# Attention with a spiking gate: the squares of a head as rows of the score product, and tokens transposed by a DMA

**Profile.** How to read it: one execution, slowest core, us unless ns; L and a number is a source line. 1 busy time by engine, 2 the same in 40 slices (tenths; PEclk the granted TensorE clock), 3 DMA queues, 4 the chain that set the end, 5 groups by cost and what they waited for, 6 DMA issues and landing times.

```text
span 2478.1 us, 67896 instructions
## 1 busy us (share of the span) xinstructions
PE 2409.4 (97%) x25556; PEld 1007.1 (41%) x25556; DVE 1525.2 (62%) x2579; ACT 1998.7 (81%) x2123; POOL 728.3 (29%) x681
## 2 busy tenths in 40 slices
PE   6999999999999999999999999999999999999996
PEld 2434344443444434344343444434444343443343
DVE  7356665566555676565666655665566765656664
ACT  3878888888888888888888888888888888888785
POOL 5123322233322233222333222333222332223420
PEclk8999999999999999999999999999999999999999
DMA  5021120201203011030211202112020110302100
GB/s 144 11 61 45 37 86 19 75 32 53 69 19 88 33 46 61 27 96 19 58 48 39 84 19 74 32 56 68 18 88 35 46 61 26 97 19 59 65 19 27
DMA packets 61645, 127.60 MB, mean 51 GB/s; under 512 B 15889, under 2 KB 17170, under 8 KB 58898
## 3 DMA queue, kind: packets, MB, share of 16 engines
q1 hardware_dynamic: 61042, 122.86, 15.9%
q10 hardware_dynamic: 288, 0.39, 0.1%
HBM read 89.11 MB, written 34.08 MB: 50 GB/s over the span
## 4 chain that ended last, share of the span: by engine, by line
PE 94%; DVE 2%; ACT 2%; issue 1%; DMA 0%; ACTq 0%; SPq 0%; POOL 0%; DVEq 0%; POOLq 0%
PE acc L668 39%; PE scores L695 22%; PE aux L581 14%; PE aux L572 13%; PE aux L587 2%; PE aux L563 2%; ACT e L868 2%; PE aux L637 2%; PE aux L649 1%; DMA q_scratch<-q_lo 0%; DVE cnt L996 0%; DMA const<-consts 0%; DVE h_t L984 0%; DVE acc_t L1030 0%; DVE r L978 0%
## 5 line engine op out<-in xcount | busy, mean ns | idle before, releaser
L868 ACT ACTIVATE e<-scores 128x1024 f32<-128x1024 f32 x2048 | 1956.7, 1025 | 427.5 <-PE scores L695 424.7
L668 PE MATMUL acc<-e,v_ones 128*32 128x512 f32 (+1 forms) x10240 | 1015.5, 514 | 7.3 <-issue 4.1
L695 PE MATMUL scores<-query_stack,key_stack 49*128 49x512 f16 x4096 | 693.0, 382 | 20.4 <-ACT e L868 16.1
L1244 POOL TENSOR_TENSOR r_squared<-r 128x512 f32<-128x512 f32 x256 | 268.6, 1049 | 902.3 <-DVE r L978 883.8
L668 PEld LDWEIGHTS acc<-e,v_ones 128*32 128x32 f32 x10240 | 267.5, 109 | 476.8 <-issue 356.7
L572 PE MATMUL aux<-xn_t,w_fc 64*128 64x512 f16 x3024 | 452.2, 377 | 2.7 <-DVE y_sb L959 1.8
L581 PE MATMUL aux<-w_proj,h_t 64*128 64x256 f16 x6144 | 436.0, 269 | 0.0
L695 PEld LDWEIGHTS scores<-query_stack,key_stack 49*128 49x128 f16 x4096 | 157.9, 94 | 593.6 <-ACT e L868 513.4
L581 PEld LDWEIGHTS aux<-w_proj,h_t 64*128 64x128 f16 x6144 | 333.3, 94 | 98.9
L1247 POOL TENSOR_TENSOR h_t<-r_squared,h_t 128x512 f16<-128x512 f32 x256 | 308.9, 1207 | 37.3 <-POOL r_squared L1244 1.7
L1009 DVE STREAM_TRANSPOSE acc_t<-acc 128x512 f32<-128x512 f32 x128 | 91.4, 714 | 309.4 <-PE acc L668 307.2
(11 more groups left out here) (74 smaller groups left out, 1064.6 us busy)
## 6 DMA issues: line engine op xcount, KB each, us to landing
key_stack<-q_scratch SPq DMA_DIRECT2D x381, 64.0 KB
query_stack<-q_scratch SPq DMA_DIRECT2D x381, 64.0 KB
x_tok<-x SPq DMA_DIRECT2D x16, 1024.0 KB, 4.9
x_out<-x SPq DMA_DIRECT2D x32, 512.0 KB, 3.8
out<-x_out SPq DMA_DIRECT2D x31, 512.0 KB, 2.7
q_scratch<-q_hi SPq DMA_DIRECT2D x32, 256.0 KB
q_scratch<-q_lo SPq DMA_DIRECT2D x32, 256.0 KB
query_stack<-c_scratch SPq DMA_DIRECT2D x128, 4.0 KB
```

Source lines behind the costliest of these rows:

```text
L668: ins = nc.tensor.matmul(acc[STRIP * n:STRIP * (n + 1), cols], v_ones[:, j, G * g + n, :], e[:, tile, n % 2, cols], start=j == 0 and low = ...
L695: return nc.tensor.matmul(bank, key_stack[base:base + 49, at, j * P:(j + 1) * P], query_stack[base:base + 49, at, half * HALF:(half + 1) * ...
L868: nc.scalar.activation(e[:, tile % NE, :, :], scores[tile % 2][:, :, :], ACT.Exp, scale=4.0 if exact else SCORE_SCALE).then_inc(s.exp_done, 1)
L1244: nc.gpsimd.tensor_tensor(r_squared[:, :], tile, tile, ALU.mult).then_inc(s.rsq_set, 1)
```

**Starting point.**

- time before: 2479.93 us, median of 3 runs (2478.24 to 2480.42)
- span of the profiled execution: 2478.1 us
- TensorE (PE): 2409.4 us busy, 97%
- VectorE (DVE): 1525.2 us, 62%
- ScalarE (ACT): 1998.7 us, 81%
- GpSimd (POOL): 728.3 us, 29%
- DMA: 127.60 MB, mean 51 GB/s

**Computes.**

```python
xn = _layernorm(x, axis=-1)
# s: attention
xh = xn.reshape(B, N, NUM_HEADS, DIM_HEAD)
q = jnp.einsum('bnhd,hed->bnhe', xh, Wq)
scores = jnp.einsum('bnhe,bmhe->bhnm', q, q) / NORM          # NORM = DIM_HEAD ** -0.5
attn = jax.nn.softmax(scores, axis=-1)
res = jnp.einsum('bhnm,bmhe->bnhe', attn, q)
s = res.reshape(B, N, D) @ Wp.T + bp
# g: silu of the mean spike count of y over five steps
h = jnp.square(jax.nn.relu(jnp.einsum('bsd,fd->bsf', xn, W_fc)))
y = jnp.einsum('bsf,df->bsd', h, W_proj)
...
return x + s * g
```

**Change tried.** The squares of q are now rows of the score product itself. GpSimd squares q and scales the squares into a third part beside the high and low part; a stack has 64 rows for a head in place of 49, with 16 rows of a constant on the side of the keys against the 16 squares on the side of the queries. The product that summed the squares, its PSUM bank, its row in DRAM and its loads go. The constant shift of the scores moves into the bias of the exponential. The check of the ranges now looks at the sums of the softmax, and is closed behind the last batch.

For every batch but the first, VectorE splits the normalised tokens into high and low fp16 parts in SBUF, and one transposing DMA writes both parts as features by tokens; TensorE's transposes and the splits from PSUM go. The first batch keeps them. The order of the groups is now by features first (chunk), then by halves of the tokens, and the parts of q of a chunk are stored as soon as that chunk is done.

```diff
-ROWS = 64 + 49
+ROWS = 64 + 64
-TWO_CROW = 0x6C006C00
-CROW = 4096.0
+TWO_SQUARES = 0x74007400
+SQUARES = 16384.0
-PREP = [(XT, k) for k in range(4)] + [(Q, k) for k in range(4)] + [(C, k) for k in range(2)]
+PREP = [(kind, 2 * chunk + half) for chunk in range(KD) for kind in (XT, Q) for half in range(NH)]
-PLAIN = [(XT, 2, 0, 0), (XT, 3, 1, 0), (Q, 0, 1, -1), (Q, 1, 3, 0), (Q, 2, 3, -1), (Q, 3, 5, 0), (C, 0, 5, -1), (C, 1, 7, 0)]
+PLAIN = [(XT, 2, 0, 0), (XT, 3, 1, 0), (Q, 0, 1, -1), (Q, 1, 3, 0), (Q, 2, 3, -1), (Q, 3, 5, 0)]
...
-        if n == 1:
+        if n == 1 and exact:
             whole = [(XT, k, (6 if first else 10) + k) for k in range(2)]
...
-            whole = [(kind, k, at[half][which]) for kind, k, half, which in PLAIN]
+            whole = [(kind, k, at[half][which]) for kind, k, half, which in PLAIN if exact or kind != XT]
...
-            parts, base = q_scratch.rearrange("(i w) s e n -> w s e i n", w=2)[odd], BASES[odd]
-            return [(stack[base + row:base + row + DH, at, :], parts[part, :, at, :])
-                    for stack, order in ((key_stack, (0, 0, 1)), (query_stack, (0, 1, 0))) for row, part in zip((0, 16, 33), order)]
+            rows, base = q_scratch.rearrange("(i w) s e n -> w (s e) i n", w=2)[odd], BASES[odd]
+            return [(stack[base + to:base + to + size, at, :], rows[row:row + size, at, :])
+                    for stack, to, row, size in ((key_stack, 0, 0, DH), (key_stack, 16, 0, DH), (key_stack, 48, DH, DH),
+                                                 (query_stack, 0, 0, 3 * DH), (query_stack, 48, 0, DH))]
...
+                def turn_x(b, parity):
+                    wait_apart(sp, s.xnt_set, b * 4 + 4)
+                    wait_apart(sp, s.pe_done[FC], (b - 1) * 16)
+                    sp.dma_start_transpose(xn_runs[parity], x_parts).then_inc(s.xt_in, 16)
...
+                    if not last and not exact:
+                        turn_x(b + 1, 1 - parity)
...
-                    store_q(b + 1)
+                    scratch_free(b + 1)
+                    for chunk in range(KD):
+                        store_q(b + 1, chunk)
...
-                        pe.wait_ge(s.xnt_set, b * 4 + (k + 1))
+                        if exact or (isinstance(b, int) and b == 0):
+                            pe.wait_ge(s.xnt_set, b * 4 + (k + 1))
+                        else:
+                            pe.wait_ge(s.xt_in, b * 16)
...
-                        pe.wait_ge(s.sq_set, b * 4 + (2 * k + 2))
-                        for chunk in range(KD):
-                            ins = nc.tensor.matmul(bank[0:H, :], head_sum[:, chunk, :], q_sq[:, chunk, k * HALF:(k + 1) * HALF],
-                                                   start=chunk == 0, stop=chunk == KD - 1)
...
-                        return nc.tensor.matmul(bank, key_stack[base:base + 49, at, j * P:(j + 1) * P],
-                                                query_stack[base:base + 49, at, half * HALF:(half + 1) * HALF], start=True, stop=True)
+                        return nc.tensor.matmul(bank, key_stack[base:base + 64, at, j * P:(j + 1) * P],
+                                                query_stack[base:base + 64, at, half * HALF:(half + 1) * HALF], start=True, stop=True)
...
-                                                 scale=4.0 if exact else SCORE_SCALE).then_inc(s.exp_done, 1)
+                                                 bias=0.0 if exact else minus_shift[:, 0:1], scale=4.0 if exact else SCORE_SCALE) \
+                                .then_inc(s.exp_done, 1)
...
+                def x_split(b, k):
+
+                    chunk, half = k // 2, k % 2
+                    tiles, here = slice(4 * half, 4 * half + 4), slice(chunk * P, (chunk + 1) * P)
+                    dve.wait_ge(s.xn_set, b * 8 + (4 * half + 4))
+                    wait(dve, s.xt_in, (b - 1) * 16)
+                    nc.vector.tensor_scalar(x_part[:, 0, chunk, tiles, :], x_tok[:, tiles, here], XS, None, ALU.mult).then_inc(s.xhi_set, 1)
+                    dve.wait_ge(s.xhi_set, b * 4 + (k + 1))
+                    nc.vector.scalar_tensor_tensor(x_part[:, 1, chunk, tiles, :], x_tok[:, tiles, here], XS, x_part[:, 0, chunk, tiles, :],
+                                                   ALU.mult, ALU.subtract).then_inc(s.xnt_set, 1)
...
+                    if not exact:
+                        dve.wait_ge(s.ok_set, b * 8 + (unit + 1))
+                        nc.vector.scalar_tensor_tensor(sum_ok[:, :, :], acc_t[:, :, sums:sums + 1], SUMMAX, sum_ok[:, :, :],
+                                                       ALU.is_le, ALU.mult).then_inc(s.ok_set, 1)
                     nc.vector.reciprocal(recip[:, :, :], acc_t[:, :, sums:sums + 1]).then_inc(s.recip_set, 1)
...
+                        for k in range(4 if not exact else 0):
+                            tasks.append((apply_at + apply_by * TT + 0.3 * k, x_split, (b + 1, k)))
...
-                    nc.gpsimd.tensor_tensor(q_sq[:, chunk, cols], q_hi[:, chunk, cols], q_hi[:, chunk, cols], ALU.mult).then_inc(s.sq_set, 1)
+                    wait(pool, s.sq_set, b * 4 + k)
+                    nc.gpsimd.tensor_tensor(q_product[:, :], q_hi[:, chunk, cols], q_hi[:, chunk, cols], ALU.mult).then_inc(s.sq_link, 1)
+                    wait(pool, s.q_out[chunk], b * 48)
+                    wait_apart(pool, s.sq_link, b * 4 + (k + 1))
+                    nc.gpsimd.tensor_scalar(q_sq[:, chunk, cols], q_product[:, :], -1.0 / SQUARES, None, ALU.mult).then_inc(s.sq_set, 1)
```

More of the change, by code:

```diff
@@ L55 @@
 SCORE_SCALE = 4.0 / (QS * QS)
[L56 to L57 removed]
+TWO_SQUARES = 0x74007400
+SQUARES = 16384.0
 SHIFT = 15.5
[L61 removed]
+SUMMAX = 1.0e36
+Q2MAX = 3.96
 XS = 1024.0
@@ L92, in spike_thresholds @@
     return found
-FC, Y, PROJ, XT, Q, C = "fc", "y", "proj", "xt", "q", "c"
-COUNT = {FC: KF * NH, Y: TT // 2, PROJ: TT // 2, XT: KD * NH, Q: KD * NH, C: NH}
-PREP = [(XT, k) for k in range(4)] + [(Q, k) for k in range(4)] + [(C, k) for k in range(2)]
+FC, Y, PROJ, XT, Q = "fc", "y", "proj", "xt", "q"
+COUNT = {FC: KF * NH, Y: TT // 2, PROJ: TT // 2, XT: KD * NH, Q: KD * NH}
+PREP = [(kind, 2 * chunk + half) for chunk in range(KD) for kind in (XT, Q) for half in range(NH)]
 TAIL = [(PROJ, k) for k in range(2, 4)]
-BANK = {FC: [k % KF % 3 for k in range(16)], Y: [1, 2, 1, 2], PROJ: [2, 0, 2, 0], XT: [0, 0, 2, 0], Q: [0, 2, 2, 1], C: [1, 0]}
+BANK = {FC: [k % KF % 3 for k in range(16)], Y: [1, 2, 1, 2], PROJ: [2, 0, 2, 0], XT: [0, 0, 2, 0], Q: [0, 2, 2, 1]}
 TERMS = ((0, 0), (0, 1), (1, 0))
@@ L199, in plan @@
             at = [[index for start, index in starts if 12 * half - 1e-6 <= start < 12 * half + 12 - 1e-6] for half in range(9)]
-            whole = [(kind, k, at[half][which]) for kind, k, half, which in PLAIN]
+            whole = [(kind, k, at[half][which]) for kind, k, half, which in PLAIN if exact or kind != XT]
         for kind, k, slot in whole:
-            if not (exact and kind == C):
-                slots[slot].append((1, kind, k, None, 0, True, True))
-                ends[(1, kind, k)] = slot + 0.98
+            slots[slot].append((1, kind, k, None, 0, True, True))
+            ends[(1, kind, k)] = slot + 0.98
     if exact:
@@ L227, in __init__ @@
         self.out_done = sem(f"{way}_out_done")
-        self.q_out = sem(f"{way}_q_out")
-        self.c_out = sem(f"{way}_c_out")
+        self.q_out = [sem(f"{way}_q_out{chunk}") for chunk in range(KD)]
         self.scored = sem(f"{way}_scored")
@@ L234, in __init__ @@
         self.xnt_set = sem(f"{way}_xnt_set")
+        self.xt_in = sem(f"{way}_xt_in")
         self.y_set = sem(f"{way}_y_set")
@@ L244, in __init__ @@
         self.qlo_set = sem(f"{way}_qlo_set")
-        self.c_set = sem(f"{way}_c_set")
-        self.min_set = sem(f"{way}_min_set")
+        self.ok_set = sem(f"{way}_ok_set")
         self.cnt_link = sem(f"{way}_cnt_link")
@@ L260, in __init__ @@
         self.h_set = sem(f"{way}_h_set")
+        self.sq_link = sem(f"{way}_sq_link")
         self.sq_set = sem(f"{way}_sq_set")
@@ L361, in build @@
         wp_stage = s_b[:, :].rearrange("p (g d) -> p g d", g=NG // 2)
+        x_parts = q_store[:, :, :].rearrange("p t d -> p (t d)").bitcast(FP16)
+        x_part = x_parts.rearrange("p (s k t d) -> p s k t d", s=2, k=KD, t=TT)
+        xn_runs = [t[:, :, :].rearrange("p k n -> p (k n)").bitcast(FP16).rearrange("p (m r) -> p m r", r=P) for t in xn_t]
         fc_rows, proj_again = x_tok, q_store
@@ L436, in run @@
             def run(s, exact):
-                stack_loads = 16 * (4 if exact else 14)
+                stack_loads = 16 * (4 if exact else 10)
                 def load_x(b):
-                    wait_apart(sp, s.pe_done[XT], b * 4)
+                    if exact or (isinstance(b, int) and b == 1):
+                        wait_apart(sp, s.pe_done[XT], b * 4)
+                    else:
+                        wait_apart(sp, s.xnt_set, b * 4)
                     wait_apart(sp, s.vones_set, b * 4)
```

(53 more changed lines are left out.)

139 lines of the change are left out of this document (60 added, 79 removed).

**Forecast.** TensorE, busy 97% of the span, was taken to bound the kernel. With 59.7 us removed, about 4 us given back and 1 to 2 us won at the edges, it predicted 2422 us, range 2411 to 2441 us.

**Outcome.** The edit hardly moved the run time (-0.3%).

Over nine runs each, the kernel after takes 2471.07 us (2468.47 to 2474.04), the kernel before 2478.34 us; the ratio is 0.997, with a 95% interval from 0.996 to 0.9979. The kernel is 0.3% faster, 7 us of the 56 us forecast, and outside the forecast range of 2411 to 2441 us.

A forecast was written before the change was run, and what follows sets the result against it.

The forecast's parts named there:

- 59.7 us of its work: On TensorE: the product that summed the squares, 19.4 us, and 240 of 256 transposes, 40.3 us, leave and shorten the time.
- 4 us come back: In the batches' thinned turns: ScalarE may take back a few us; about 4 us given back in all.
- 1 to 2 us are won at the edges: At start and end together: some 3 us saved at the start, 1 to 2 us added at the end.
- a sentence about ScalarE: Within a batch: exponentials need 131 us (128 x 1025 ns) of some 150 us, so ScalarE does not become the limit.
- To count nothing for the 64 rows: Score product on TensorE: 64 rows in place of 49, same 512 columns, counted as costing nothing (377 ns beside 382).
- The term for the transposes: TensorE, line 637: 256 transposes cost 43.0 us; the first batch's stay, so 240 go, 40.3 us.
- The term for the sums of squares: TensorE, line 649: the product that summed the squares goes altogether, 19.4 us.
- The saving at the start: Before the first scores: only the first half of the features stands ahead of them, saving some 3 us.
- the 1 to 2 us predicted: At the end: the check of the sums adds 1 to 2 us.
- The risk that the prediction did weigh: Transposing DMA, some 30 us of room: if it takes 40 us, TensorE waits 10 us in 15 batches, 2570 us.

**Why the prediction was wrong.**

The prediction said that TensorE bounds the kernel, that 59.7 us of its work leave, that 4 us come back and 1 to 2 us are won at the edges, and so 2422 us. Measured were 2471.1 us, 7.3 us under the 2478.3 us of before.

The step that failed is a sentence about ScalarE: "the exponentials need 131 us (128 x 1025 ns), so ScalarE does not become the limit, though it may take back a few us". It took the duration of the exponential from the kernel before, while the diff changes that very instruction, by a bias that comes from SBUF: the bias has no term in the sum, and no reason is given for that. **The main cause of the small gain is this bias operand.** It makes each of 2048 exponentials 1113 ns long in place of 1025. With the constant shift moved from the bias into the rows of squares, the kernel took 2435.1 us, 36.0 us less. That edit also shortened GpSimd's scaling pass (1522 to 618 ns), and the first exponential came 2.8 us earlier with it; how much of this the bias has was not separated. A bias of zeros added to the kernel before, with GpSimd's work as it was, cost 30.9 us by itself (2509.0 us). The Trainium skill, "ScalarE: Activation LUTs", section "What ACT_TABLE_LOAD costs", says that each per-partition operand adds about 93 ns to an activation; the traces agree, with 89 ns at 1024 columns and 92 ns at 512.

That a longer exponential costs time although ScalarE was busy only 81% is the second half of the error. The prediction compared sums over a batch: 131 us of exponentials against some 150 us. The limit is inside a turn, one of the 40 pieces of a batch's plan. With two score banks, the last score product of a turn of four tiles waits for an exponential, and the next turn's first exponential waits for what TensorE does behind that product. Such a turn holds two exponentials in its loop: without the bias it takes 4.18 us, whether the plan gives TensorE 6, 12 or 30 pieces of the feed-forward part and the projection in it, and with the bias 4.36 us. There are eight of them in a batch, which makes 1.4 of the 2.2 us that the bias costs a middle batch (147.76 to 149.97 us). The rest lies in turns of three tiles; those with little other work have a floor too, 3.26 us without and 3.35 us with the bias.

To count nothing for the 64 rows was right: a score product takes 382 to 383 ns with 49 and with 64 rows.

The term for the transposes, 40.3 us, was too high by a fifth: without a bias, the transposing DMA gains 32.9 us over TensorE's transposes (2468.0 to 2435.1 us), with it 28.6 us. In each batch two of the four groups of transposes stood in turns that shrank by the full 0.69 us; the other two turns came down onto their floor first (4.82 to 4.18 and 3.56 to 3.26 us). The first batch got 3.0 us longer with the DMA (154.8 to 157.8 us).

The term for the sums of squares, 19.4 us, was wrong by most of it. Their turns were 0.36 us shorter per batch without them, in fifteen batches some 5 us, though their products made 1.2 us a batch; they stood in turns at or near their floor, and for most of that time TensorE idled in their place. Without the bias and with TensorE's transposes kept, the rest of the change gave 10.1 us (2478.1 to 2468.0 us). Besides these 5 us it holds an earlier start (35.5 in place of 42.7 us) and the loss of a gap: a turn just ahead of the last batch takes 7.2 us in the kernel before and 3.4 us here, and only the kernels with the old product show it. Why that gap goes was not tried and stays open.

The saving at the start, 3 us in the prediction, was seen too small and then more than given back: the first exponential came at 38.0 us in place of 42.7, but the first batch took 159.0 us in place of 153.3. VectorE came to the statistics of the next tokens before these had landed (2.85 us idle), and further on to their normalising and splits, each time ahead of a relu that TensorE needs. In the longest turn, 9.08 us, TensorE waits 3.7 us for GpSimd's `h_t`, made from such a relu (who waited for whom, us in total, times, longest):

```profile
PE aux L591 <- POOL h_t L1266: 3.7, 1, 3.7
```

On the kernel without the bias, all this work placed about two and a half turns later gave 7.7 us (2435.1 to 2427.4 us); on the kernel after itself it was not tried. At the end, from the start of the last exponential to the end of the span are 22.8 us, where before had 22.1; without the bias the same stretch takes 23.6 us, so the 1 to 2 us predicted were about right.

The risk that the prediction did weigh, a transposing DMA of 40 us that TensorE must wait for, was none. In a middle batch of the kernel after it was issued at 996.1 us and landed 7.3 us later, and the first product that needs it ran at 1022.0 us, as planned (the instructions on the transposed tokens: count, shortest, median and longest in ns, first and last start in us):

```profile
L573 PE MATMUL aux<-xn_t,w_q x12: 379/379/390, 1022.0 to 1041.8; 128*128 128x512 f16 x12
L452 SPq DMA_TRANSPOSE xn_t<-q_store x1: 4026/4026/4026, 996.1 to 996.1; - x1
...
DMA to landing us min/median/max: 7.3/7.3/7.3
```

The sum of the prediction is a gain of 57.2 us (59.7 - 4 + 1.5). Without the bias the kernel gained 43.0 us (2478.1 to 2435.1 us), 14.2 us short: 7.4 in the transposes (32.9 for 40.3) and 6.8 in all else (10.1 for 16.9, the sums of squares with the edges and what was to be given back). The bias took 36.0 us more, which leaves 7. Of the 14 us short, the placing of work can win about as much back without the bias: 7.7 us by the later statistics in the first batch, 7.2 us by a plan that moves other work into the turns that the loop bounds (2427.9 us), and both together 15.5 us (2419.6 us). With the first batch's old places for q besides, the kernel took 2418.2 us, 2.5% below before; that it lies 4 us below the forecast does not bear the forecast out, since it has edits that the change had not.

**What to carry to other kernels.**

When a diff touches the operands of an instruction that runs thousands of times, give that instruction a new price before anything else; a constant that is the same for all rows can often ride in a product or in another pass that is there anyway. Compare engines within the smallest loop that couples them (here two banks, two exponentials and the products between), not by their busy shares over the whole: an engine that shows idle time in every turn can still set the length of the turn. Work taken out of a turn shortens it only down to the length that such a loop sets, until other work moves in, so look at where it stood before counting it.

**What the runs showed of the hardware.**

- A bias from SBUF made an activation of ScalarE 89 ns longer at 1024 columns (medians; by the means 88) and 92 ns at 512, with a bias of zeros as with the shift.
- GpSimd's `tensor_scalar` on 128x512, from fp32 to fp16, took 1522 ns with one operation and 618 ns with two. The two kernels here with the one form show 1492 to 1522 ns, the seven with the other 617 to 621 ns. Why one operation takes longer than two was not tried.
- A DMA that transposes 1 MB within SBUF took 4.0 us of the queue's issue and landed 7.1 us after its start (median of 15), where a plain load of 1 MB from DRAM took 4.8 us. The Trainium skill, "Advanced Engine Details and Errata", section "X-Bar Transpose (TRN2)", calls such transfers as fast as regular ones; here one was about 1.5 times as long. Apart from the four turns that lost TensorE's transposes, the turns of a middle batch are within 0.02 us as long with it as without it, the last one excepted (3.69 beside 3.60 us).
- In the first batch of the kernel with the shift in the rows, TensorE idled 3.95 us in the stretch from 40 to 50 us, and the mean granted clock of the stretch behind it was 0.74 of 2.4 GHz, so part of it ran at the lower level, 1.2 GHz; in the same stretch the kernel before had 0.94. The turn with the wait took 10.2 us, where it takes 3.5 us without it, so the wait cost more than its own length (stretch, then busy us and count for PE, PEld, DVE, ACT and POOL, granted clock, DMA share, GB/s):

```profile
40.00:50.00 10.00, 6.05 (x59) 1.94 (x58) 6.00 (x10) 6.47 (x7) 5.44 (x4) 0.91 1.02 191
50.00:60.00 10.00, 10.00 (x84) 3.79 (x80) 8.94 (x22) 4.86 (x6) 7.46 (x8) 0.74 0.38 96
```
